# Six-layer decoder on one core: graph-attention transposes one turn later, feed-forward interwoven with causal attention, last rows in halves

### What does this kernel compute?

```python
def gat_layer(x, adj, W, a_self, a_neigh, b):            # stage B: two layers, 8 heads, 256 nodes, 4 graphs
    feat = jnp.einsum('nf,hfo->hno', x, W)
    e = einsum('hno,ho->hn', feat, a_self)[:, :, None] + einsum('hno,ho->hn', feat, a_neigh)[:, None, :]
    e = leaky_relu(e, 0.2) + MASK_VAL * (1.0 - adj)[None]
    alpha = softmax(e, axis=-1)
    out = einsum('hnm,hmo->hno', alpha, feat) + b[:, None, :]
    return elu(out.transpose(1, 0, 2).reshape(N, -1))

def _L0_ffn_ref(x, w1, w3, w2):                          # stage C
    w1q, w3q, w2q = ternary_quant(w1), ternary_quant(w3), ternary_quant(w2)   # 682 hidden
    return (silu(x @ w1q.T) * (x @ w3q.T)) @ w2q.T

def _L1_attn_ref(x, Wq, Wk, Wv, Wo):                     # stage D: 16 heads of 16, causal, rotary q and k
    ...

x = layernorm(x + linear_attention(x))                   # stage A, norm 0
x = layernorm(x + graph_attention(ctx_512, x))           # stage B, norm 1
x = layernorm(x + _L0_ffn_ref(x, w1, w3, w2))            # stage C, norm 2
x = layernorm(x + _L1_attn_ref(x, Wq, Wk, Wv, Wo))       # stage D, norm 3
x = layernorm(x + latent_cross_attention(x, ctx_512))    # stage E, norm 4
x = layernorm(x + moe_top2_of_8(x))                      # experts, norm 5
```

### What does the change do?

Stage B: the probabilities get five slots instead of four; TensorE transposes four loop steps behind instead of three, and what follows (mixing, bias and minimum, exponential, outputs) moves back by one step, with one more step of the loop. The residual and statistics of norm 1, half 1, move from ahead of stage C into its first steps, and its scaling from step 1 to the end of stage C's first half.

Stages C and D: the transposes for half 1 come between the two tile pairs of the second product of half 0. In half 1 the statistics of norm 2, half 0, come two steps earlier, its transposes go ahead of the last hidden chunk, and the queries, keys and values of tiles 0 and 1 go ahead of the second product. That product runs chunk by chunk over a pair of tiles instead of tile by tile. Queries and keys of tiles 2 and 3 are made among the head transposes of tiles 0 and 1, and tile 2 is rotated ahead of the 32 steps; the first four tiles have split buffers of their own in part. The residual and norm of half 1 go behind the rotations of tiles 0 and 1.

End: the last expert's sum, statistics and norm of half 1 run in pairs of tiles, with the scaling of half 0 between them, and the last half is stored in two stores.

```diff
--- before.py
+++ after.py
@@ -181,9 +181,9 @@
...
         nl = carve(A1, 6208, 2, 512)
-        eb, pb, ptb = carve(A1, 7232, 2, 512), carve(A1, 8256, 4, 512), [carve(A0, a, 4, 512) for a in (0, 6144)]
+        eb, pb, ptb = carve(A1, 7232, 2, 512), carve(A1, 8256, 5, 512), [carve(A0, a, 4, 512) for a in (0, 6144)]
         g_v, g_m = carve(A1, 11328, 2, D), carve(A1, 11840, 2, D)
-        nmax_b, sum_b = carve(A1, 12352, 4, 2), carve(A1, 12360, 4, 2)
+        nmax_b, sum_b = carve(A1, 12352, 5, 2), carve(A1, 12362, 5, 2)
         trow = [carve(R1, 512 * i, PT, rows=TR) for i in range(2)]
@@ -193,7 +193,8 @@
...
         vp, t1, t2 = carve(A1, 0, 6, 512), carve(A1, 3072, 512), carve(A1, 3584, 512)
-        roped, rp = carve(A1, 4096, 2, 512), carve(A1, 5120, 2, 2048)
+        roped = carve(Q0, 1024, 2, 512)
+        rp = [carve(A0, 4096, 2048), carve(A0, 6144, 2048)] + [carve(A1, 5120 + 2048 * (T % 2), 2048) for T in range(2, TILES)]
         pd, ns_d = carve(A1, 9216, 6, 384), carve(A1, 11520, 3, 384)
@@ -332,10 +333,10 @@
...
                 sp.dma_start(MW[:, (e % 4) * 1536:(e % 4 + 1) * 1536], moe[:, e, :]).then_inc(slot_ld[e % 4], 16)
-            for p in range(NPAIR):
-                sp.wait_ge(x_ready, 5 * TILES + TPP * (p + 1))
-                sp.dma_start(out[:, TPP * p:TPP * (p + 1), :], X[:, TPP * p:TPP * (p + 1), :]).then_inc(stored, 16)
-            sp.wait_ge(stored, 16 * NPAIR)
+            for a, b in ((0, TPP), (TPP, TPP + 2), (TPP + 2, TILES)):
+                sp.wait_ge(x_ready, 5 * TILES + b)
+                sp.dma_start(out[:, a:b, :], X[:, a:b, :]).then_inc(stored, 16)
+            sp.wait_ge(stored, 48)
 
@@ -505,7 +506,7 @@
...
                         last = transpose(ps[:, mt * S + s * P:mt * S + (s + 1) * P],
-                                         pb[:, n % 4, s * S + mt * P:s * S + (mt + 1) * P])
+                                         pb[:, n % 5, s * S + mt * P:s * S + (mt + 1) * P])
                 last.then_inc(b_pt, 1)
@@ -534,7 +535,7 @@
...
                 edge_sums(1)
-                for k in range(GN + 6):
+                for k in range(GN + 7):
                     if k + 2 < GN:
@@ -544,11 +545,11 @@
...
                         swiglu_in(0, (0,))
-                    if 3 <= k < GN + 3:
-                        gat_turn(k - 3)
-                    if k >= 8 and k % 4 == 0:
-                        gat_mix((k - 8) // 4)
-                    if k == 48 + 9:
+                    if 4 <= k < GN + 4:
+                        gat_turn(k - 4)
+                    if k >= 9 and k % 4 == 1:
+                        gat_mix((k - 9) // 4)
+                    if k == 48 + 10:
                         gat_out(0)
@@ -573,18 +574,30 @@
...
             def stage_c(p):
-                swiglu_in(p, range(0 if p else 2, HC))
-                norm_transposes(1 + p, 1 - p)
-                for tt in range(TPP):
-                    n = 2 * TILES + TPP * p + tt
-                    if tt % 2 == 0:
-                        ps = claim(4 + tt // 2, (r_done, n + 2))
-                    for i, (k, g_) in enumerate((k, g_) for k in range(HC) for g_ in (hg_lo, hg_hi)):
-                        if tt == 0:
+                if p == 0:
+                    swiglu_in(0, range(2, HC))
+                else:
+                    swiglu_in(1, range(HC - 1))
+                    norm_transposes(2, 0)
+                    swiglu_in(1, (HC - 1,))
+                    pe.wait_ge(ld["wd"], 32)
+                    for T in range(2):
+                        queries_keys(T, T)
+                    values(0, 2)
+                for tp in range(2):
+                    ps = claim(4 + tp, (r_done, 2 * TILES + TPP * p + 2 * tp + 2))
+                    for k in range(HC):
+                        if tp == 0:
                             pe.wait_ge(c_lo, HC * p + k + 1)
-                        last = pe.matmul(ps[:, (tt % 2) * D:(tt % 2 + 1) * D], g_[:, k, tt * P:(tt + 1) * P],
-                                         w2t[:, k, :], start=(i == 0), stop=(i == 2 * HC - 1))
-                    last.then_inc(y_ready, 1)
+                        for tt in (2 * tp, 2 * tp + 1):
+                            for g_ in (hg_lo, hg_hi):
+                                last = pe.matmul(ps[:, (tt % 2) * D:(tt % 2 + 1) * D], g_[:, k, tt * P:(tt + 1) * P],
+                                                 w2t[:, k, :], start=(k == 0 and tt % 2 == 0 and g_ is hg_lo),
+                                                 stop=(k == HC - 1 and g_ is hg_hi), skip_group_check=True)
+                            if k == HC - 1:
+                                last.then_inc(y_ready, 1)
+                    if p == 0 and tp == 0:
+                        norm_transposes(1, 1)
 
@@ -658,19 +671,16 @@
...
                 for c in range(4):
-                    last = transpose(ps[:, c * P:(c + 1) * P], rp[:, T % 2, (at + c) * P:(at + c + 1) * P])
+                    last = transpose(ps[:, c * P:(c + 1) * P], rp[T][:, (at + c) * P:(at + c + 1) * P])
                 last.then_inc(rp_ps, 1)
...
 
-                pe.wait_ge(ld["wd"], 32)
-                for T in range(2):
-                    queries_keys(T, T)
-                values(0, 2)
                 fold_outputs()
...
                         turn_heads(T, i)
+                    queries_keys(T + 2, T + 3)
 
@@ -718,7 +728,6 @@
...
 
-                queries_keys(2, 7)
                 scores(0)
@@ -726,7 +735,7 @@
...
                     if T < TILES:
-                        if i == 0:
+                        if i == 0 and b:
                             queries_keys(T + 1, 6)
@@ -992,23 +1001,23 @@
...
             def stage_b():
-                for k in range(GN + 8):
+                for k in range(GN + 9):
                     if k + 1 < GN:
...
                         act.wait_ge(b_e, n + 1)
-                        if n >= 4:
-                            act.wait_ge(b_pt, n - 3)
+                        if n >= 5:
+                            act.wait_ge(b_pt, n - 4)
                         for s in range(2):
-                            last = act.activation(pb[:, n % 4, s * S:(s + 1) * S], eb[:, n % 2, s * S:(s + 1) * S],
-                                                  ACT.Exp, bias=nmax_b[:, n % 4, s:s + 1], scale=-1.0,
-                                                  accum_out=sum_b[:, n % 4, s:s + 1])
+                            last = act.activation(pb[:, n % 5, s * S:(s + 1) * S], eb[:, n % 2, s * S:(s + 1) * S],
+                                                  ACT.Exp, bias=nmax_b[:, n % 5, s:s + 1], scale=-1.0,
+                                                  accum_out=sum_b[:, n % 5, s:s + 1])
                         last.then_inc(b_exp, 1)
...
                         linear_out(1)
-                    if k >= 11 and (k - 11) % 4 == 0 and k - 11 < GN:
-                        f = (k - 11) // 4
+                    if k >= 12 and (k - 12) % 4 == 0 and k - 12 < GN:
+                        f = (k - 12) // 4
                         act.wait_ge(b_m, f + 1)
@@ -1040,6 +1049,8 @@
...
                     n = HC * p + k
+                    if p and k == HC - 1:
+                        norm_moves(2, 0)
                     if k < HC:
@@ -1069,7 +1080,7 @@
...
                     act.wait_ge(rp_ps, 4 * (T - 1))
-                slots = rp[:, T % 2, :].bitcast(F32R).rearrange("p (a h d i) -> p a h d i", a=2, h=AH, d=4)
+                slots = rp[T].bitcast(F32R).rearrange("p (a h d i) -> p a h d i", a=2, h=AH, d=4)
                 v = roped[:, T % 2, :].rearrange("p (a h i) -> p a h i", a=2, h=AH)
@@ -1085,10 +1096,9 @@
...
                 values(1, 2)
-                fold_outputs((0, 1))
                 rounded(0)
-                fold_outputs((2, 3))
                 rounded(1)
+                fold_outputs(range(4))
                 for T in range(2):
@@ -1212,7 +1222,6 @@
...
             stage_c(1)
-            norm_moves(2, 0)
             stage_d()
@@ -1250,14 +1259,15 @@
...
 
-            def statistics(L, p):
+            def statistics(L, p, first=0, end=TPP):
                 if L < 5:
                     dve.wait_ge(r_done, L * TILES + TPP * (p + 1))
-                for tt in range(TPP):
-                    last = dve.bn_stats(stat6[:, TPP * p + tt, :], R[:, TPP * p + tt, :])
+                tiles = range(TPP * p + first, TPP * p + end)
+                for T in tiles:
+                    last = dve.bn_stats(stat6[:, T, :], R[:, T, :])
                 link(last)
-                for tt in range(TPP):
-                    last = dve.bn_aggr(mean_var[:, TPP * p + tt, :], stat6[:, TPP * p + tt, :])
+                for T in tiles:
+                    last = dve.bn_aggr(mean_var[:, T, :], stat6[:, T, :])
                 last.then_inc(stats_ready, 1)
@@ -1276,17 +1286,12 @@
...
 
-            def norm_scale(L, p):
-                dve.wait_ge(rstd_ready, 2 * L + p + 1)
-                dve.wait_ge(stats_ready, 2 * L + p + 1)
```

(94 more changed lines are left out.)

### Where does the old version spend its time?

One profiled execution on the slowest core, in us unless ns is written; L12 is line 12 of the kernel. 1 busy time (PEld: TensorE's weight loads), 2 busy tenths in 40 slices (PEclk: granted clock), 3 DMA queues, 4 the chain that ended last, 5 costly groups with the idle time before them and its releaser, 6 DMA issues.

```text
span 692.0 us, 13381 instructions
## 1 busy us (share of the span) xinstructions
PE 606.7 (88%) x4374; PEld 483.7 (70%) x4374; DVE 490.5 (71%) x1523; ACT 395.7 (57%) x1176; POOL 272.2 (39%) x465
## 2 busy tenths in 40 slices
PE   6978878999877987788888679999999999999992
PEld 2567555888765764656666568888777898888882
DVE  1657999877966565788977568777788585544456
ACT  1537668888734427988887446655556564333230
POOL 2305465655632010555694284444456223222001
PEclk9989979999979999999999979999999999999997
DMA  8600000711021004000000000000001111000001
GB/s 239 237 1 2 0 2 3 227 48 62 1 107 45 1 2 182 1 2 1 1 1 2 1 1 1 2 1 1 1 2 48 46 46 47 0 1 1 1 0 62
DMA packets 7545, 24.82 MB, mean 36 GB/s; under 512 B 2125, under 2 KB 3085, under 8 KB 6861
## 3 DMA queue, kind: packets, MB, share of 16 engines
q1 hardware_dynamic: 7477, 23.97, 10.6%
HBM read 22.92 MB, written 1.05 MB: 35 GB/s over the span
## 4 chain that ended last, share of the span: by engine, by line
PE 64%; DVE 18%; ACT 8%; issue 6%; POOL 3%; DMA 1%; DVEq 0%; POOLq 0%; SPq 0%; ACTq 0%
PE bank L884 12%; PE bank L353 9%; PE bank L897 6%; PE bank L817 4%; PE bank L774 3%; PE bank L793 3%; PE bank L572 3%; PE bank L833 3%; DVE A L1373 2%; ACT A L1126 2%; PE bank L393 2%; DVE A L1382 2%; DVE stat L1257 2%; PE bank L519 2%; PE bank L642 2%
## 5 line engine op out<-in xcount | busy, mean ns | idle before, releaser
L353 PE MATMUL bank<-ident,A 128*128 128x128 f32 x864 | 126.1, 284 | 30.5 <-POOL A L1822 12.3
L353 PEld LDWEIGHTS bank<-ident,A 128*128 128x128 f32 x864 | 99.9, 146 | 49.9 <-POOL A L1822 20.7
L1822 POOL TENSOR_SCALAR A<-A 128x256 f32<-128x256 f32 x128 | 83.4, 662 | 63.4 <-DVE A L1364 61.9
L1148 ACT ACTIVATE A<-bank,A 128x256 f32<-128x256 f32 x128 | 58.9, 472 | 55.6 <-DVE A L1613 55.5
L1841 POOL TENSOR_SCALAR A<-A 128x256 f32<-128x256 f32 x128 | 59.2, 479 | 65.8 <-DVE A L1607 65.2
L1841 POOL TENSOR_SCALAR A<-A,sum_d 128x128 f32<-128x128 f32 (+1 forms) x128 | 57.6, 469 | 59.8 <-DVE sum_d L1576 59.7
L884 PE MATMUL bank<-RF 128*128 128x512 f32 x288 | 67.7, 390 | 0.0
L1004 ACT ACTIVATE A<-A 128x256 f32<-128x256 f32 x128 | 63.4, 501 | 0.3 <-DVE A L1373 0.3
L884 PEld LDWEIGHTS bank<-RF 128*128 128x128 f32 x288 | 53.3, 188 | 10.6
L1126 ACT ACTIVATE A<-A,nmin_d 128x128 f32<-128x128 f32 (+1 forms) x128 | 56.9, 462 | 5.2 <-DVE nmin_d L1562 5.1
L1695 DVE TENSOR_TENSOR A<-A,bank 128x512 f32<-128x512 f32 x32 | 21.9, 688 | 52.9 <-ACT A L1194 28.0
(11 more groups left out here) (185 smaller groups left out, 1500.5 us busy)
## 6 DMA issues: line engine op xcount, KB each, us to landing
MW<-moe_dram SPq DMA_DIRECT2D x8, 768.0 KB, 4.2
MW<-ffn_dram SPq DMA_DIRECT2D x3, 768.0 KB, 17.0
MW<-m_q_dram SPq DMA_DIRECT2D x2, 1024.0 KB, 7.5
MW<-m_o_dram SPq DMA_DIRECT2D x1, 2048.0 KB, 8.2
MW<-m_kcq_dram SPq DMA_DIRECT2D x2, 768.0 KB, 7.2
XT<-x_t_dram SPq DMA_DIRECT2D x2, 512.0 KB, 5.6
X<-x_dram SPq DMA_DIRECT2D x1, 1024.0 KB, 14.2
out_dram<-X SPq DMA_DIRECT2D x2, 512.0 KB, 2.6
```

The costliest lines, as they stand in the source:

```text
L353: return pe.transpose(dst, src, ident[:])
L1148: last = act.activation(pe_[:, n % 6, s * S:(s + 1) * S], bank[n % 3][:, s * S:(s + 1) * S], ACT.Exp, bias=nmax_e[:, n % 6, s:s + 1], accu ...
L1822: last = pool.tensor_scalar(w, w, sum_b[:, n % 4, s:s + 1], 1.0, ALU.mult, ALU.mult)
```

### What were the times without the change?

| | before |
|---|---|
| median of 3 runs | 691.61 us (691.4 to 693.15) |
| profiled execution, its own time | 693.9 us |
| its span in the trace | 692.0 us |
| PE busy | 606.7 us (88%) |
| PE weight load busy | 483.7 us (70%) |
| DVE busy | 490.5 us (71%) |
| ACT busy | 395.7 us (57%) |
| POOL busy | 272.2 us (39%) |
| PE share of the chain that ended last | 64% |

### What happened to the run time?

New time over old: 0.9898, so faster.

| | median, us | lowest to highest | runs |
|---|---|---|---|
| before | 692.36 | 691.4 to 693.85 | 6 |
| changed | 684.92 | 681.71 to 688.44 | 6 |

The ratio is 0.9898, with a 95% interval of 0.986 to 0.9935; the medians differ by 7.4 us. The profiled execution of the changed kernel took 684.26 us, and its span is 682.5 us, 9.5 us shorter than before. Ratios here are formed over undisturbed runs, so one can stand a little beside the quotient of two medians of all runs.

The account below looks back on a forecast made before the run. It took TensorE to carry most of the last-ending chain, with VectorE the limit from 75 to 120 us and no engine full from 160 to 185 us. Terms 3 + 9 + 2.2 = 14 us gave 678 us, range 671 to 686.

Parts of the forecast that it names:

- these 9 us: Stages C and D: 3 us at the start of C, 4 us at the start of D, 2 us from tile 2's rotation.
- Moving the residual and statistics of the graph attention's second half behind the first gates: Start of stage C: TensorE, busy 3.38 of 7 us, no longer waits for VectorE's work on half 1; 3 us.
- The hand-over to the causal attention: Start of stage D: queries and keys made before the second product let rotation and splitting run under it; 4 of 5.4 us.
- The rotation of tile 2 taken out of the 32 steps: Stage D: rotating ahead of the steps takes VectorE work out of a stretch that it paces; 2 us.
- The end: End of kernel: VectorE's waits for GpSimd, 1.48 and 1.46 us, filled wholly and by half; 2.2 us.
- the step that failed: Stage B: transposes one turn later and a fifth slot close most of 1.9 us, turns behind gain as much; 3 us.

Follow-up runs that it names:

- the edit alone: Kernel before with only stage B's part changed (transposes one turn later, five slots of probabilities instead of four): 695.26 us against 692.49, ratio 1.0044.

### Why was the prediction wrong?

**The direction and the place of the gain.** Forecast were 14 us less, 9 of them at the start of stages C and D. The direction was right. The main cause of the measured 7.4 us is the hand-over there: TensorE makes the queries, keys and values of the first tiles ahead of the feed-forward's second product, so that rotation and split run under it. With only that order put back the changed kernel took 692.61 us, against 684.92 with it and 692.49 before; the first gate of the feed-forward to the first scores is 53.0 us with it and 60.5 without. In the kernel before the same stretch is 57.5 us. So the whole gain needs this order, but the 7.7 us are not its worth alone. Another part of the change leans on it: the residual add now comes behind the rotations and holds a bank of TensorE's results, and with the queries put back TensorE waited 5.4 us for that bank, which it doesn't in the kernel before. Of the 4.5 us gained no run separates the shares of the first queries, of the second product by chunks, and of the queries of tile 2, which took TensorE 1.98 us right ahead of the first scores before and now stand among the head transposes.

**The terms of these 9 us.** Moving the residual and statistics of the graph attention's second half behind the first gates was forecast at 3 us and gave 2.9 (last graph turn to first gate 9.1 us before, 6.2 after); no run has this move alone, but the three kernels with it stand at 6.1 to 6.8 us and the five others at 8.5 to 9.2. The hand-over to the causal attention was forecast at 4 us and gave 4.5. The rotation of tile 2 taken out of the 32 steps was forecast at 2 us, and is the smaller miss: the steps took 104.9 us before and 103.8 after, and 105.1 with everything changed but stage B. VectorE's relief there is worth 0 to 1 us.

**The end.** Forecast 2.2 us; every kernel with the end in pairs of tiles needs 15.0 us from the last expert gate to the end of the span, every other one 17.7. That is 2.7 us, and alone it took 690.71 us against 692.49 (ratio 0.9964).

**Stage B, the step that failed.** The forecast read 1.9 us of slack from 160 to 185 us and concluded that transposes one turn later would gain 3 us in stage B. Alone, that part made the kernel slower: 695.26 us against 692.49, ratio 1.0044 (1.0013 to 1.0075). The slack stayed: TensorE was busy 23.18 of 25 us in that stretch of the changed kernel and 23.11 before. The wait for GpSimd, which the step was to remove, did not set the pace: from 70 to 205 us it is 5.8 us shorter in the changed kernel (20.7 to 14.9), but GpSimd waits 5.6 us longer for VectorE and ScalarE 3.8 us longer for the edge sums. The wait was handed on. With 120 useless products in turns 8 to 27 (matmuls whose result is overwritten at once), which held TensorE's clock at full from 75 to 120 us, the last turn is moved out at 204.3 us with the later transposes and at 204.0 without: there they are worth nothing.

The forecast also had no term for TensorE's clock, and how much that cost is not shown. With the edit alone TensorE had 1.93 us of work between 80 and 85 us of the span and was then granted 0.50 (1.2 GHz) from 85 to 90 us; there sixteen small products took 1.94 us instead of 1.07, and the stage ended 2.8 us later than before. The useless products kept the clock at 1.00 there and the stage ended 4.2 us sooner. Against the clock as the whole cause stands that the kernel before was granted 0.57 from 85 to 90 us too, that from 45 us to the last turn the clock is 0.91 with the edit and 0.92 without, and that the edit was two turns behind by 80 us (6 and 8 moved out) and still two by 120 us (22 and 24). The Trainium skill, page "TensorE: Matmul & The Clock Gate", section "What's actually happening", says that "the default state is throttled, and activity releases the throttle"; the trace agrees, with 1.00 from 75 to 90 us where the useless products kept TensorE busy for 14.79 of 15 us, and 0.80 without them, where it was busy for 10.69.

**The size of the whole.** The profiled pair is 9.5 us apart, the medians 7.4 us. The changed kernel's six executions are spread by their clock: two at a mean granted clock of 0.946 took 688.4 us, one at 0.966 took 681.71. The kernel before stays within 691.4 and 693.85 in its six. So of the 6.8 us between the sum of the terms (14.2) and the medians (7.4), 4.6 lie in stage B (3 forecast, 1.6 lost in the profiled pair), about 1 in the steps of the causal attention, 0.5 and 0.5 were won back in the hand-over and at the end, and 2.1 are the gap between the profiled pair and the medians. The kernel before happened to be profiled in the longest of its six executions.

**What stays open.** Why the later transposes slow stage B was not taken apart: they begin one turn later, the mixing of four turns also moved by one step, and the clock differs. The profiled execution of this part alone is one of the slower half of twelve (698.91 us, six at 697.13 to 699.47); two others took 690.94 and 691.32 us, and their stages aren't on record. With useless products in turns 8 to 27 the totals (695.29 with the edit, 694.57 without) didn't fall although stage B became shorter; in the profiled execution of the edit the 4.4 us went into the causal attention's steps at a lower clock, and of the other executions only the totals are known. Whether the later transposes cost anything inside the changed kernel isn't settled: with stage B as before it took 683.96 us instead of 684.92, and the ratios are 0.9826 and 0.9898, but their intervals overlap (0.977 to 0.9882 and 0.986 to 0.9935) and one execution of 675.17 us weighs in the lower one.

### What carries over to other kernels?

A long wait in the table is worth only what the engine behind it can use: where VectorE is busy 44.46 of 45 us, a slot more and a turn more of distance only move the wait to another engine. At a hand-over between stages, put the next stage's first products ahead of the last long product of the old one, so that the vector work between them runs under it, and look at which banks the old stage still holds, since a moved residual can make the old order impossible to go back to. Take more than one execution before trusting a stage's length: the same graph-attention code ended at 207.3, 208.5 and 208.9 us in three. And look at the same place of the kernel before, before calling a low clock the cause: it was granted 0.57 there as well.

### What did the runs show of the hardware that was not expected?

The same program can fall into steps of time with the clock it is granted: twelve executions of the kernel with only the later transposes took 697.1 to 699.5 us at a mean granted clock of 0.947, 692.9 to 693.4 at 0.951 to 0.952 and 690.9 to 691.3 at 0.966. The Trainium skill, page "TensorE: Matmul & The Clock Gate", section "What's actually happening", says that the chip's look at activity runs freely and doesn't start with the kernel, so that the moment of a change differs between runs; that fits these groups, and no run here shows the cause directly. The tie is not strict: of the changed kernel with its first queries put back, one execution at 0.946 took 690.95 us and seven at 0.951 took 692.42 to 694.23.

Useless matmuls where TensorE stands waiting went with a shorter stage: in one profiled execution each, 120 of them brought the last turn of stage B from 205.7 to 204.0 us in the kernel before and from 208.5 to 204.3 us in the edited one, with the granted clock from 75 to 90 us at 1.00 instead of 0.86 and 0.80. With 168 of them the clock was at 1.00 from 75 to 120 us too, but the last turn came at 208.2 and 208.3 us. The time as a whole didn't fall either (694.57 us against 692.78 with the 120), so it is no recipe.
